# Attention and state-space stages written out for all 16 images in place of loops over pairs of images

### What is the reference?

```python
x = x + window_attention(_gn(x))
x = x + triangle(_gn(x))
t = _to_tokens(x)                                   # 16 x 3136 x 32
t = t + _L2_attn_ref(_ln_t(t), Wq, Wk, Wv)          # touched
t = t + _L2_ffn_ref(_ln_t(t), ...)
t = t + _L3_attn_ref(_ln_t(t), ...)                 # touched
t = t + _L3_ffn_ref(_ln_t(t), ...)

def _L2_attn_ref(input, Wq, Wk, Wv):
    q, k, v = (jnp.einsum('bsd,ed->bse', input, W) for W in (Wq, Wk, Wv))
    scores = jnp.einsum('bqe,bke->bqk', q, k) / 32
    return jnp.einsum('bqk,bke->bqe', jax.nn.softmax(scores, axis=2), v)

def _L3_attn_ref(x, ...):
    h_f = _mamba3(x, fwd...)                        # a state-space layer over the 3136 tokens
    h_b = _mamba3(x[:, ::-1, :], bwd...)[:, ::-1, :]
    return h_f + h_b
```

### What was edited?

The helper `images` of both stages calls the body for every image with the image's number as a constant, instead of four calls and a loop over a register. The order of images, buffers and instructions of each engine is the same; counts and addresses become constants.

```diff
         def images(eng, body):
 
-            body(0, 0, True)
-            body(1, 1, True)
-            with eng.Fori(1, B // 2 - 1) as i:
-                for u in range(2):
-                    body(i * 2 + u, u, True)
-            body(B - 2, 0, True)
-            body(B - 1, 1, False)
+            for b in range(B):
+                body(b, b % 2, b < B - 1)
...
         def images(eng, body):
-            body(0, 0, True)
-            body(1, 1, True)
-            with eng.Fori(1, B // 2 - 1) as i:
-                for u in range(2):
-                    body(i * 2 + u, u, True)
-            body(B - 2, 0, True)
-            body(B - 1, 1, False)
+            for b in range(B):
+                body(b, b % 2, b < B - 1)
```

### What did one profiled run look like?

The page is one execution under the profiler, slowest core; times in us unless marked ns, Lnnn a source line. Parts: engine busy times, 40 slices in busy tenths (PEclk is TensorE's granted clock), DMA queues, the critical chain, the costliest instruction groups (busy, mean ns, idle before and its releaser), DMA issues. The chain is left out here.

```text
span 6034.7 us, 116925 instructions
## 1 busy us (share of the span) xinstructions
PE 5112.0 (85%) x43065; PEld 2331.4 (39%) x43065; DVE 4408.9 (73%) x7274; ACT 2924.7 (48%) x4592; POOL 313.3 (5%) x146
## 2 busy tenths in 40 slices
PE   4667766865999999999999976988999999998698
PEld 2444435531223332223333223434444444444344
DVE  7888774555878888877888715857877877786577
ACT  1323333530566666666666653035655655565300
POOL 0232210000000000000000010000000000000100
PEclk6988888985899999999999997999999999998799
DMA  1000000035000000000000020011111111113201
GB/s 50 2 2 2 2 2 34 23 93 137 1 25 15 15 15 15 15 28 15 15 15 15 17 54 9 0 66 34 36 27 40 35 28 40 34 28 66 51 0 43
DMA packets 59150, 172.33 MB, mean 29 GB/s; under 512 B 33025, under 2 KB 37121, under 8 KB 51969
## 3 DMA queue, kind: packets, MB, share of 16 engines
q1 hardware_dynamic: 57680, 158.13, 10.2%
q10 hardware_dynamic: 912, 6.69, 0.5%
HBM read 97.00 MB, written 67.57 MB: 27 GB/s over the span
## 5 line engine op out<-in xcount | busy, mean ns | idle before, releaser
L955 DVE TENSOR_REDUCE attn_block_max<-PS 128x1 f32<-128x448 f32 x2800 | 1549.3, 617 | 344.8 <-PE PS L857 340.5
L941 ACT ACTIVATE attn_probs<-PS,attn_sigma 128x896 f32<-128x896 f32 (+1 forms) x1456 | 1349.6, 976 | 651.6 <-PE PS L888 641.7
L857 PE MATMUL PS<-attn_keys,attn_queries 96*128 96x448 f16 x2800 | 1011.0, 368 | 75.0 <-DMA attn_queries<-queries_d 61.5
L888 PE MATMUL PS<-attn_queries,attn_keys 98*128 98x448 f16 x2800 | 957.1, 357 | 38.3 <-ACT attn_probs L941 31.0
L902 PE MATMUL PS<-attn_probs,attn_values 128*32 128x448 f32 x5600 | 755.5, 556 | 2.3 <-ACT attn_probs L941 2.3
L857 PEld LDWEIGHTS PS<-attn_keys,attn_queries 96*128 96x128 f16 x2800 | 272.8, 97 | 907.2 <-DVE attn_block_max L955 710.7
L2119 ACT ACTIVATE mamba_ex<-PS 128x448 f32<-128x448 f32 x896 | 437.2, 539 | 154.2 <-PE PS L1970 146.5
L2336 DVE TENSOR_TENSOR mamba_mix<-mamba_ex,mamba_gs 128x896 f32<-128x896 f32 x448 | 486.4, 1086 | 33.3 <-ACT mamba_ex L2119 10.6
L396 PE MATMUL PS<-ffn_xe,ffn_const 128*128 128x448 f32 x896 | 419.6, 552 | 21.0 <-DVE ffn_xe L533 19.9
L888 PEld LDWEIGHTS PS<-attn_queries,attn_keys 98*128 98x128 f16 x2800 | 261.5, 98 | 277.0 <-ACT attn_probs L941 138.0
L533 DVE TENSOR_TENSOR ffn_xe<-N,PS 128x448 f32<-128x448 f32 x448 | 266.9, 619 | 101.2 <-PE PS L387 78.9
(11 more groups left out here) (293 smaller groups left out, 7263.6 us busy)
## 6 DMA issues: line engine op xcount, KB each, us to landing
mamba_taps<-tokens_d SPq DMA_DIRECT2D x64, 392.0 KB, 6.8
out_d<-mamba_out SPq DMA_DIRECT2D x32, 392.0 KB
mamba_add_val<-out_d SPq DMA_DIRECT2D x16, 784.0 KB, 33.8
attn_keys<-keys_d SPq DMA_DIRECT2D x16, 588.0 KB, 5.1
attn_queries<-queries_d SPq DMA_DIRECT2D x16, 588.0 KB, 7.2
sums_d<-attn_result SPq DMA_DIRECT2D x16, 404.2 KB
values_d<-prep_vt SPq DMA_DIRECT2D x16, 400.0 KB, 4.4
attn_values<-values_d SPq DMA_DIRECT2D x16, 400.0 KB, 7.4
```

What stands on the lines that cost most here:

```text
L857: pe.matmul(ring_bank(n)[:, 0:CH], queries[u][0:PARTS, n // NCH * P:(n // NCH + 1) * P], keys[u][0:PARTS, n % NCH * CH:(n % NCH + 1) * CH] ...
L888: mm = pe.matmul(PS[:, 2 * ((s + u) % 2) + k % 2, 0:CH], keys[u][:, k * P:(k + 1) * P], queries[u][:, s // PAIRS * CH:(s // PAIRS + 1) * C ...
L941: act.activation(probs[:, (c + u) % 2, p % 4, 0:n, :], PS[:, bank:bank + n, 0:CH], ACT.Exp, scale=sigma[:, 0:1]).then_inc(probs_ready, 1)
L955: dve.tensor_reduce(block_max[:, n // NCH, n % NCH:n % NCH + 1], ring_bank(n)[:, 0:CH], AX.X, ALU.max).then_inc(ring_used, 1)
```

### How fast was the old version?

| | before |
|---|---|
| median of 3 runs (lowest to highest) | 6038.0 us (6031.78 to 6046.05) |
| profiled execution, its own time | 6036.47 us |
| its span in the profile | 6034.7 us, 116925 instructions |
| PE busy | 5112.0 us (85%) |
| DVE busy | 4408.9 us (73%) |
| ACT busy | 2924.7 us (48%) |
| mean granted TensorE clock | 0.921 of full speed |
| transfers of instructions, queues q8 and q14 | 5.91 and 1.61 MB |

### What was predicted before the run?

Both stages were taken as bound by the chain of work through the engines, which run dry at branches back. 54 to 60 us (state-space) plus 19 us (attention) gave 73 to 79 off 6038: 5964 us, between 5945 and 5990.

### Faster or slower?

Run time went down by 1.3%.

The kernel now takes 5962.3 us (median, 5957.43 to 5964.81) against 6040.81 us (6031.78 to 6046.05) before: ratio 0.9871, 95% interval 0.9854 to 0.9888. The profiled execution's span went from 6034.7 to 5960.3 us, 74.4 us less.

A forecast was written before the change was run, and what follows sets the result against it.

The forecast's parts named there:

- The step that missed: Both stages' sum: a little less than 73 to 79 us off, as a few instruction pauses may stay; 5964 us.
- The way to a slower end: Both stages: longer streams fetched late, 24 written-out images each paying about 10 or 3.2 us; about 6115 us; slower 0.03.

### Why was the prediction right?

The prediction said 5964 us by one mechanism: at the loops' branches back the engines run out of instructions, and written-out images take what the images outside the loops took. Measured 5962.3 us (ratio 0.9871, 0.9854 to 0.9888). The mechanism held; that the figure came within 2 us is in part luck.

- **The main cause is the branch back to instructions far away in the stream.** The loop held twelve images, two per turn, so five of them ended with a branch back. In the state-space stage these five took 97.2 to 98.0 us and now take 86.2 us, 57.5 of the stage's 62.2 us; in the attention five intervals of 129.7 to 131.3 us became 126.3 to 126.9 us, 18.7 of 20.2 us. With the twelve images kept in loops but only two branches back, the kernel took 5993.0 us, with two such steps in each stage.
- **It is the branch and not the register values in the waits.** 2000 idle products of TensorE, with no register value in a wait, took 63.52 us in a row; as two turns of 1000 they had a pause of 3.13 to 3.17 us at the branch, once with a second one of 1.93 us, and the images that held them were 5.7 and 7.6 us longer. A branch back over one empty instruction cost nothing that can be seen (5961.2 us for the whole kernel with five of them). Between one instruction and 1000 products no length was tried. The Trainium skill, page "Runtime: NRT & Kernel Launch", section "Instruction fetch mechanics", says that a taken branch to a target outside the instructions at hand forces a transfer of that part of the program before the engine can go on. The trace agrees: behind the branch TensorE waited 3.13 us for instructions, and the second turn of the idle products fetched 9 packets of them (0.15 MB) after the first had fetched 8 (0.13 MB) for the same work.
- **The sizes.** The prediction took 54 to 60 us for the state-space stage and 19 us for the attention from the stores that open each image; the trace after gives 62.2 and 20.2 us. It priced a written-out state-space image at 86.30 to 86.85 us, by the image ahead of the loop and the first one in it. They take 86.15 us now, and the trace before held one such image: the one behind the loop, at 86.17 us, by which 62.1 us would have come off the stage. The prediction also read TensorE as some eight tenths busy in that stage; the trace before has 1019.9 us of 1097, 93%, so there was little room to hide a pause of TensorE.
- **What the prediction did not name.** It saw a pause of 3.42 us and a loss of about 10 us per branch, and did not say where the rest is. A second pause follows the first one (2.44 us), and behind both TensorE runs at half its clock for some 10 us: the granted clock reads 0.50 from 4459.5 to 4470 us where it is 1.00 after the change. At the branch compared, the pauses are worth 6.2 us and the half clock 4.4 us.
- **Whose branch it is.** The prediction had every engine run dry. In the trace before, three are seen to wait for their own instructions: TensorE (29.6 us) and VectorE (12.4 us) in the state-space stage, ScalarE (9.5 us) and, little, TensorE (3.5 us) in the attention. They do not weigh alike. With TensorE alone in loops the state-space stage lost 56.9 of its 62.2 us and the attention 4.6 of 20.2; with TensorE alone written out the stages lost 24.2 and 18.8 us. So TensorE's branch sets the state-space stage and hides most of the price of the others'. In the attention another engine's branch does it, by the trace ScalarE's: with the other engines in loops it waited five times for its instructions, 11.1 us in all, with two branches in place of five twice (4.6 us), and after the change not at all; at the branch looked at, it stood 2.18 us and TensorE 2.96 us for it. No run has ScalarE's branch alone.
- **The step that missed.** A few microseconds were held back because some pauses for instructions might stay. None stayed: state-space images 1 to 14 take 86.15 to 86.20 us each. Between the profiled executions, 8 of the 82.3 us were eaten by stages outside the change, the largest part ahead of the attention, whose start (the maxima of image 0) lies at 1544.1 us in the profiled execution before, at 1550.7 us in the one after, and between 1546.5 and 1553.6 us in six others with the same code up to there. Between the medians 78.5 us went, from 6040.8 us where the prediction started from 6038.0. A gain larger than thought and this scatter offset each other, which is luck.
- **The way to a slower end** was that longer streams are fetched late. The trace shows the reverse: 6.27 MB of instructions are fetched after the change and 7.52 MB before, as a loop's instructions are fetched in every turn, and no image pays a pause.

### What carries over to other kernels?

Where a stage is full, measure the same event in consecutive turns of a loop (a store, a load): turns that are longer where the branch back lies give the price of the loop directly, and images written out elsewhere in the kernel give the time to expect. Here a long loop body cost 3 to 6 us of pauses per branch on the engine that sets the pace, and on TensorE 4.4 us more in the state-space stage, where its clock fell behind them. Where a stage can't be written out, put more work into a turn: two branches instead of five gave 5993.0 us, some six tenths of the gain. The pause of an engine that is not on the path can hide behind a longer one: the other engines' branches cost the state-space stage 5.3 us beside TensorE's (62.2 against 56.9 us) and 24.2 us without it.

### What did the runs show of the hardware?

- In the state-space stage and in the idle products a far branch back costs TensorE one pause of 3.1 to 3.7 us, in some programs with a second one behind it (2.3 to 2.9 us in the state-space stage with pairs of images, 1.9 us in the idle products, there at one of two places with the same body). What decides between one and two is open, and so is why TensorE's own pauses in the attention were 0.9 us at most. ScalarE and VectorE waited 2.2 to 2.5 us on the mean at theirs.
- After such pauses TensorE's granted clock fell to 0.50 although TensorE was busy again, for some 10 us in the state-space stage before and for about 5 us behind the idle loop's first branch. In the attention it fell to 0.50 as well, behind a wait of 2.96 us for ScalarE.
- Waits and addresses taken from registers cost little: looped images of 86 us in which no branch falls were 0.7 to 0.8 us longer with loops on all engines. That bounds the register work; no run has it alone.
